# Layer 0's folded product with K = 64 in 64x64 tiles, side columns in 64x64 tiles ahead of the inverse x step, and 64 outputs in the inverse y and forward columns steps

**Profiler page.** One profiled execution on the slowest core, in us unless ns is written; L12 is line 12 of the kernel. 1 busy time (PEld: TensorE's weight loads), 2 busy tenths in 40 slices (PEclk: granted clock), 3 DMA queues, 4 the chain that ended last, 5 costly groups with the idle time before them and its releaser, 6 DMA issues.

```text
span 1103.3 us, 49166 instructions
## 1 busy us (share of the span) xinstructions
PE 1035.3 (94%) x22676; PEld 553.7 (50%) x22676; DVE 597.0 (54%) x632; ACT 457.9 (42%) x895; POOL 162.8 (15%) x312
## 2 busy tenths in 40 slices
PE   5899999899999999899999999899999999999985
PEld 2555555555455445555555554634443434466653
DVE  5577888655555556655556666311221333277754
ACT  3345655323334334223334443233444343556525
POOL 2022212011111111011111111111212112121100
PEclk9899999999999999999999999999999999999999
DMA  9288888479888888589889888477776555100000
GB/s 321 50 206 204 207 187 222 141 206 264 250 253 260 241 225 232 161 215 263 256 258 272 253 228 238 129 172 184 187 179 141 135 131 118 33 7 2 1 2 20
DMA packets 67005, 194.50 MB, mean 176 GB/s; under 512 B 22288, under 2 KB 24848, under 8 KB 59536
## 3 DMA queue, kind: packets, MB, share of 16 engines
q1 hardware_dynamic: 54512, 138.38, 46.6%
q0 software_dynamic: 12288, 52.97, 17.8%
HBM read 138.32 MB, written 52.95 MB: 173 GB/s over the span
## 4 chain that ended last, share of the span: by engine, by line
PE 85%; DVE 6%; issue 4%; ACT 2%; SPq 2%; DMA 1%; DVEq 0%; ACTq 0%
PE psum L687 16%; PE psum L673 15%; PE psum L719 12%; PE psum L701 7%; PE psum L658 5%; PE psum L645 5%; PE psum L591 4%; PE psum L578 4%; PE psum L630 2%; PE psum L735 2%; PE psum L743 1%; SPq L404 1%; DMA wspec<-in_spec 1%; DVE wspec L1430 1%; DVE vt L1362 1%
## 5 line engine op out<-in xcount | busy, mean ns | idle before, releaser
L1145 ACT ACTIVATE x_now<-psum,conv_bias 128x512 f32<-128x512 f32 x256 | 156.7, 687 | 377.9 <-PE psum L701 289.7
L1362 DVE STREAM_TRANSPOSE vt<-psum 128x1024 f32<-128x1024 f32 x64 | 126.0, 1969 | 172.1 <-PE psum L645 172.1
L1333 DVE STREAM_TRANSPOSE xt<-x_now 128x1024 f32<-128x1024 f32 x100 | 199.3, 2031 | 15.5 <-ACT x_now L1145 9.0
L1339 DVE STREAM_TRANSPOSE ft<-psum 128x1024 f32<-128x1024 f32 x50 | 100.8, 2017 | 190.7 <-PE psum L578 190.7
L687 PE MATMUL psum<-halo,conv 64*32 64x512 f32 x3072 | 188.9, 593 | 5.3 <-issue 5.2
L673 PE MATMUL psum<-halo,conv 128*128 128x512 f32 x384 | 182.3, 609 | 1.0 <-ACT x_now L1145 0.7
L515 POOL DMA_DIRECT2D activations<-x_now x192 | 94.4, 492 | 599.7 <-PE psum L687 408.4
L355 ACT ACTIVATE spec<-psum 32x128 f32<-32x128 f32 x372 | 143.5, 386 | 71.2 <-PE psum L591 67.3
L719 PEld LDWEIGHTS psum<-dft,vt 64*64 64x64 f32 x8192 | 130.0, 135 | 74.1 <-issue 72.8
L719 PE MATMUL psum<-dft,vt 64*64 64x64 f32 x8192 | 145.3, 221 | 0.8 <-issue 0.8
L673 PEld LDWEIGHTS psum<-halo,conv 128*128 128x128 f32 x384 | 67.3, 188 | 88.9 <-issue 80.1
(11 more groups left out here) (172 smaller groups left out, 796.5 us busy)
## 6 DMA issues: line engine op xcount, KB each, us to landing
halo<-activations SPq DMA_DIRECT2D x768, 132.0 KB, 3.4
activations<-x_now POOLq DMA_DIRECT2D x192, 264.0 KB, 4.1
wspec<-in_spec SPq DMA_DIRECT2D x64, 256.0 KB, 5.5
xcol<-in_xcol SPq DMA_DIRECT2D x16, 384.0 KB, 5.3
x_now<-in_ser SPq DMA_DIRECT2D x2, 1024.0 KB, 7.0
spec<-in_onehot SPq DMA_DIRECT2D x8, 256.0 KB, 5.4
wspec<-in_causal SPq DMA_DIRECT2D x8, 256.0 KB, 6.0
tower_out<-ft POOLq DMA_DIRECT2D x64, 8.0 KB, 3.5
```

What stands on the lines that cost most here:

```text
L1145: copy(x_now[:, k, 16 * u:16 * u + 16, 0:G], acc[u].rearrange("p (i j) -> p i j", j=G), ACT.Prelu, bias=conv_bias[:, l:l + 1], alpha=SLOPE ...
L1333: vec.transpose(xt[:, 32 * m:32 * m + 32, :], src).then_inc(s_xt, 1)
L1362: vec.transpose(vt[:, k].rearrange("p h r o -> p (h r) o").rearrange("p y o -> p o y"), backed.rearrange("p a b -> p (a b)").rearrange("p ...
```

**Starting point.**

| | before |
|---|---|
| median of 3 runs | 1103.02 us (1101.64 to 1108.11) |
| span of the profiled execution | 1103.3 us |
| TensorE busy | 1035.3 us (94%) |
| VectorE busy | 597.0 us (54%) |
| ScalarE busy | 457.9 us (42%) |
| folded product of layer 0 (line 658) | 67.2 us, 128 instructions |
| side columns (line 701) | 98.9 us, 1536 instructions |
| inverse y step (line 645) | 74.7 us, 2048 instructions |
| forward columns step (line 591) | 57.2 us, 3200 instructions |
| chain that ended last | TensorE 85%, VectorE 6% |

**Task.**

```python
h = concatenate([grid, x], -1) @ P_w + P_b           # 5 -> 32 channels
h = transpose(h, (0, 3, 1, 2))
for i in range(4):
    h_ft = fft.rfft2(h)
    w_c = spec_wr[i] + 1j * spec_wi[i]
    out_modes = einsum('bixy,ioxy->boxy', h_ft[:, :, :16, :16], w_c)
    spec = fft.irfft2(out_modes, s=(64, 64))
    conv = conv2d(h, conv_w[i], (1, 1), 'SAME') + conv_b[i]   # 3x3, 32 -> 32
    h = leaky(spec + conv)                            # slope 0.01
h = leaky(transpose(h, (0, 2, 3, 1)) @ Q1_w + Q1_b)
out = (h @ Q2_w + Q2_b)[..., 0]
```

**Patch.** The folded product contracts 64 instead of 96 rows: each column parity needs only three of the four window columns (36 rows of `xcol` per half of the partitions, and 28 fixed rows). Each bank gets two products, one per output half, and two banks and two halves make four 64x64 tiles. The side columns are merged to 64 outputs and moved from the end of the pair to behind the centre product; the inverse y and forward columns steps issue one matmul with 64 outputs instead of two with 32. In the pairs of layers 1 and 2, the next pair's forward rows step moves between the two row steps, and the banks are now closed by the row step. GpSimd's stores wait for other steps; `xcol` is loaded in two pieces per pair, 72 rows instead of 48; the fixed rows are 2 x 28 instead of 48 and `fold_p` is larger and lies in `halo`. The core of the diff:

```diff
 columns_forward:
                         for h in range(2):
-                            for i in range(2):
-                                k0, g = ri * MODES + 4 * kyb + 2 * h + i, 64 * h + 32 * i
-                                z = mm(columned(n)[g:g + 32, 64 * kyb:64 * kyb + 64], ft[:, k0, :], ey[:, ri, :],
-                                       start=(ri == 0), stop=(ri == 1))
+                            k0, g = ri * MODES + 4 * kyb + 2 * h, 64 * h
+                            z = mm(columned(n)[g:g + 64, 64 * kyb:64 * kyb + 64],
+                                   ft[:, k0:k0 + 2, :].rearrange("p k c -> p (k c)"), ey[:, ri, :],
+                                   start=(ri == 0), stop=(ri == 1))
 columns_back:
-                    for h in range(2):
-                        for cg in range(2):
-                            g = 64 * il + 32 * h
-                            z = mm(backed[g:g + 32, cg, 256 * ri:256 * ri + 256],
-                                   iy[64 * cg:64 * cg + 64, m, 32 * h:32 * h + 32],
+                    for cg in range(2):
+                        g = 64 * il
+                        z = mm(backed[g:g + 64, cg, 256 * ri:256 * ri + 256], iy[64 * cg:64 * cg + 64, m, :],
...
-            def convolve_first(T, u):
+            def convolve_first(T, v):
                 k, p = T % 2, T % PAIRS
                 if T > 0:
-                    pe.wait_ge(s_x, evicted(T - 1, u))
-                if u == 0:
-                    pe.wait_ge(s_xcol[k], 16 * (p // 2 + 2))
-                mm(acc[u], conv0[:, u // 2, :], xcol[0:96, k, HALF * u:HALF * u + HALF], start=True, stop=False,
-                   skip_group_check=True)
+                    pe.wait_ge(s_x, evicted(T - 1, v + 2))
+                if v == 0:
+                    pe.wait_ge(s_xcol[k], 32 * (p // 2 + 2))
+                for f in range(2):
+                    for h in range(2):
+                        u, s = v + 2 * h, f ^ h
+                        z = mm(acc[u][64 * s:64 * s + 64, :], conv0[64 * f:64 * f + 64, h, :],
+                               xcol[64 * f:64 * f + 64, k, HALF * u:HALF * u + HALF], start=True, stop=False,
+                               skip_group_check=True)
 convolve_columns:
-                pe.wait_ge(s_seg, 2 * (T - PAIRS) + 2)
                 pe.wait_ge(s_side[T % 2], halo_loads(T))
-                for r in range(2):
-                    for f in range(2):
-                        for h in range(2):
-                            s, u = 1 - f ^ h, v + 2 * h
-                            g = 32 * (2 * s + (r ^ h))
-                            z = mm(acc[u][g:g + 32, :], edge_x[l - 1][64 * f:64 * f + 64, h, r, :],
+                for f in range(2):
+                    for h in range(2):
+                        s, u = 1 - f ^ h, v + 2 * h
+                        z = mm(acc[u][64 * s:64 * s + 64, :],
+                               edge_x[l - 1][64 * f:64 * f + 64, h, :, :].rearrange("p a n -> p (a n)"),
...
 first_pair (layer 0):
                 spectral(T, 0)
-                convolve_first(T, 2)
+                spectral(T, 1)
                 spectral(T, 2)
-                convolve_first(T, 3)
-                spectral(T, 1)
                 rows_forward(T + 1)
                 spectral(T, 3)
 pair (layers 1 and 2):
                 for u in units(T):
                     convolve_centre(T, u)
+                convolve_columns(T, 0)
+                convolve_columns(T, 1)
                 for part in range(4):
                     spectral(T, part)
                 convolve_rows(T, 0)
+                rows_forward(T + 1)
                 convolve_rows(T, 1)
-                rows_forward(T + 1)
-                convolve_columns(T, 0)
-                convolve_columns(T, 1)
 last_pair (layer 3): the same move of the side columns ahead of spectral
 store (GpSimd), what each of the four pieces waits for, from layer 1 on:
-                    elif i == 2:
-                        pool.wait_ge(s_fx, P + 2)
-                    elif i == 3:
-                        pool.wait_ge(s_acc, 4 * P + 2)
+                    elif P % PAIRS == 0:
+                        pool.wait_ge(s_cols if i > 1 else s_seg, 2 * (P - PAIRS) + 1 + i % 2)
+                    elif i > 1:
+                        pool.wait_ge(s_seg, 2 * (P - PAIRS) + i - 1)
+                    elif i == 1:
+                        pool.wait_ge(s_half, 2 * P + 2)
                     else:
-                        pool.wait_ge(s_seg, 2 * (P - PAIRS) + 1 + i)
+                        pool.wait_ge(s_cols, 2 * (P - PAIRS) + 2)
```

More of the change, by code:

```diff
@@ L31 @@
 GROUPS = 2 * 4 * MODES
-XCOL = 48
+XROWS, FIXED = 36, 28
 TAIL = [("ident", 128), ("w_attn", 128), ("hl", 256), ("hl_b", 1), ("wq", 256), ("wk", 64), ("wv", 64),
@@ L115, in build @@
         edge_y = [conv[:, l, 256:320].rearrange("p (a n) -> p a n", a=2) for l in range(NL - 1)]
-        edge_x = [conv[:, l, 320:448].rearrange("p (v a n) -> p v a n", v=2, a=2) for l in range(NL - 1)]
+        edge_x = [conv[:, l, 320:448].rearrange("p (h a n) -> p h a n", h=2, a=2) for l in range(NL - 1)]
         corner = [conv[:, l, 448:512].rearrange("p (a n) -> p a n", a=2) for l in range(NL - 1)]
         fold_w = sb("fold_w", [128, 4, 128])
-        fold_p = sb("fold_p", [128, 4, 96])
-        conv0 = sb("conv0", [96, 2, 128])
+        tail_small = sb("tail_small", [128, 320])
+        conv0 = sb("conv0", [128, 2, 64])
         proj = sb("proj", [128, SERIES, 4, C])
@@ L125, in build @@
         halo = sb("halo", [128, 2, 2, HALO])
+        fold_p = halo[:, 0, 0, TOP:TOP + 1024].rearrange("p (a h n) -> p a h n", a=4, h=2)
         xt = sb("xt", [128, 2 * G, C])
@@ L158, in build @@
         s_free = [sem("s_free0"), sem("s_free1")]
+        s_open = sem("s_open")
         s_seg = sem("s_seg")
+        s_cols = sem("s_cols")
         s_half = sem("s_half")
@@ L172, in build @@
         s_spec_dve = sem("s_spec_dve")
-        s_w = sem("s_w")
+        s_w = [sem("s_w0"), sem("s_w1"), sem("s_w2"), sem("s_w3")]
         s_neg = sem("s_neg")
@@ L208, in build @@
         uT = spare_p[0:64, 512:1024].rearrange("p (m n) -> p m n", m=4)
-        spare_f = flat(fold_p, "p a n -> p (a n)")
+        spare_f = tail_small
         away = spare_f[:, 0:256].rearrange("p (m n) -> p m n", m=4)
@@ L397, in _ @@
                     sp.dma_start(dft[:], dft_d).then_inc(s_dft, 16)
-                    for dst, src in ((fold_w[:], fold_w_d), (fold_p[:], fold_p_d),
+                    for dst, src in ((fold_w[:], fold_w_d), (fold_p, fold_p_d),
                                      (proj[:], proj_d)):
@@ L403, in load_weights @@
                 n = GROUPS // PIECES
-                sp.dma_start(wspec[:, n * q:n * q + n], spec_d[l, :, n * q:n * q + n]).then_inc(s_w if l > 0 else s_first, 16)
+                sp.dma_start(wspec[:, n * q:n * q + n], spec_d[l, :, n * q:n * q + n]).then_inc(s_w[q // 4] if l > 0 else s_first, 16)
             def load_columns(p):
-                sp.dma_start(xcol[0:XCOL, p % 2], xcol_d[p]).then_inc(s_xcol[p % 2], 16)
+                for f in range(2):
+                    sp.dma_start(xcol[64 * f:64 * f + XROWS, p % 2], xcol_d[p, f]).then_inc(s_xcol[p % 2], 16)
             def load_halo(T):
@@ L429, in _ @@
             for k in range(2):
-                sp.dma_start(xcol[XCOL:96, k], fixed_d).then_inc(s_xcol[k], 16)
+                for f in range(2):
+                    sp.dma_start(xcol[64 * f + XROWS:64 * f + 64, k], fixed_d[f]).then_inc(s_xcol[k], 16)
             load_columns(0)
@@ L588, in columns_forward @@
                         for h in range(2):
-                            for i in range(2):
-                                k0, g = ri * MODES + 4 * kyb + 2 * h + i, 64 * h + 32 * i
-                                z = mm(columned(n)[g:g + 32, 64 * kyb:64 * kyb + 64], ft[:, k0, :], ey[:, ri, :],
-                                       start=(ri == 0), stop=(ri == 1))
+                            k0, g = ri * MODES + 4 * kyb + 2 * h, 64 * h
+                            z = mm(columned(n)[g:g + 64, 64 * kyb:64 * kyb + 64],
+                                   ft[:, k0:k0 + 2, :].rearrange("p k c -> p (k c)"), ey[:, ri, :],
+                                   start=(ri == 0), stop=(ri == 1))
                 z.then_inc(s_fy, 1)
             def fold_weights():
-                for a in range(4):
-                    z = mm(spare[0:96, 0:128], fold_p[:, a, :], fold_w[:, a, :], start=(a == 0), stop=(a == 3))
+                for h in range(2):
+                    for a in range(4):
+                        for f in range(2):
+                            at, s = 64 * f, f ^ h
+                            z = mm(spare[at:at + 64, 64 * h:64 * h + 64], fold_p[:, a, h, at:at + 64],
+                                   fold_w[:, a, 64 * s:64 * s + 64], start=(a == 0), stop=(a == 3),
+                                   skip_group_check=True)
                 z.then_inc(s_fold, 1)
@@ L641, in columns_back @@
```

(113 more changed lines are left out.)

**After the run.** Run time went up by 1.5%.

| | before | after |
|---|---|---|
| median of 4 runs each | 1103.39 us (1101.64 to 1108.11) | 1121.79 us (1116.59 to 1124.21) |
| ratio, after to before | | 1.015 (95% interval 1.0112 to 1.0188) |
| span of the profiled execution | 1103.3 us | 1114.7 us |

What follows compares the result with a forecast made beforehand. TensorE, busy 94% of the span, was taken as the bound, with VectorE the next limit in layer 0. Layer 0 -5, layers 1 and 2 -8, layer 3 -2: 1103 - 15, rounded up for waits to 1090 us, range 1078 to 1103.

Steps and rivals of the forecast that it cites:

- save no time; moving them only reorders: Side columns: they fill the array in either form, so 64x64 tiles and the move were given no saving.
- TensorE has no gap: Layers 1 and 2: TensorE was taken to run without idle time, in the kernel before.
- Half the instructions, 0.25 us less a pair: Inverse y and forward columns steps, layers 1 and 2: 2.04 us together, about 0.25 us less a pair expected.
- 8 off: Layers 1 and 2: about 0.25 us less a pair over 32 pairs, -8 us.
- VectorE to leave 5 us of that: Layer 0: 1.7 to 2.0 us saved on TensorE, only about 0.35 us a pair arriving; 15 pairs, -5 us.
- 9.25 at the least: Layer 0: VectorE's 7.91 us, the 1.19 us start and 0.15 us handover keep the loop from about 9.25 us down.
- my strongest way to slower: Side copies needed about 3.5 us into a pair; 1 us delay beyond slack in 45 pairs gives about 1135 us.
- the outcome that I had given least chance: Whole kernel: slower 0.09, against faster by over 1% 0.50 and within 1% 0.41.

**Why the prediction was wrong.**

I forecast 1090 us, and the kernel took 1121.8 us. The main cause is the new order of TensorE's steps in layers 1 to 3 (side columns ahead of the inverse x step, the next pair's forward rows step between the two row steps), which I had priced at nothing. With the old order put back (side columns last, forward rows behind both row steps, stores as before) and the folded product and the 64-wide tiles kept, the kernel took 1099.0 us, ratio 0.9987 (0.9957 to 1.0018) to the kernel before instead of 1.0150 (1.0112 to 1.0188). With GpSimd's stores going out early in both, the old order made 1.0002 (0.9967 to 1.0037) and the new one 1.0150.

- The side columns "save no time; moving them only reorders": this is the step that failed, in layer 3 as well as in layers 1 and 2.
  - In layer 3 the side columns used to run while ScalarE and VectorE read out the bank of the front step ahead of them. Moved away, they leave TensorE waiting at the inverse y step, 0.75 to 1.4 us more in each of nine pairs. From the start of these nine front steps to the next step's start it is 14.2 to 14.3 us together in the three traces with the new order in layer 3 and 6.0 us in the five with the old one: 8.3 us. With layer 3 alone in the old order, layer 3 fell from 257.4 to 250.8 us and the median to 1115.3 us (ratio 1.0126, 1.0077 to 1.0175, which overlaps the changed kernel's).
  - In layers 1 and 2 TensorE stops inside steps, waiting for no other engine, and in the new order more often. "TensorE has no gap" there had been a misreading of the kernel before: its pairs exceed the undisturbed 13.73 us by 15.5 us in all, with seven stalls over 1 us from one weight load to the next. In the changed kernel they exceed 13.93 us by 19.3 us, with ten; with the old order put back, by 5.9 us, with two. A single trace tells this only roughly: the four with the new order in these layers have 14.3 to 21.2 us, the four with the old one 5.9 to 15.5 us. The times are clearer: with the old order in layer 3 alone the ratio is 1.0126 (1.0077 to 1.0175), with it in layers 1 and 2 too, the stores still early, 1.0002 (0.9967 to 1.0037), and with the stores as before 0.9987 (0.9957 to 1.0018).
  - All ten stalls of the changed kernel, and the seven of the kernel before, end 1.3 to 1.7 us after a 16 KB packet of the instruction queue has landed. I read this as TensorE running out of instructions; that reading rests on this regularity, on the runs with more and fewer instructions, and on the number of packets, one for about 254 of TensorE's weight loads and matmuls (153 for 38,872 after, 179 for 45,352 before). The Trainium skill's page "Advanced Engine Details and Errata", section "ISA Cache", puts an instruction cache line at 16 KB, 256 instructions. The size and the number of the packets agree with it. Why a fetch comes late more often when the side columns stand ahead of the inverse x step, I have not shown. Moving the stores later went with 5.0 us less of that excess, moving them earlier in the old order with 4.7 us more, but the times of those runs (1.0103, 1.0033 to 1.0173; 1.0002, 0.9967 to 1.0037) don't set the pacing apart from none.
- "Half the instructions, 0.25 us less a pair" in the inverse y and forward columns steps: wrong as a mechanism. In an undisturbed pair the two take 2.10 us instead of 2.04, with half the instructions, so the number of instructions did not limit them: inverse y stays at 1.02 us (1.01 before), and forward columns rise from 1.03 to 1.08 us. The undisturbed pair rose from 13.73 to 13.94 us, 6 us in 30 pairs where I had taken 8 off. What fits all four combinations of tile width and order is the number of changes of tile form in a pair: the old order with narrow tiles has four (128x128, 64x64, 64x32, 128x32) and 13.73 us; the other three have five and 13.89 to 13.94 us. No run changed that number alone. The Trainium skill's page "TensorEngine Tiling (Array Packing)", section "Key Properties", says that changing the tiling mode drains TensorE; the traces agree, with 1.00 us for the forward rows step ahead of a 64x64 step and 0.86 us ahead of a 64x32 one.
- Fewer instructions do pay, elsewhere than I said: in the new order the kernel with 32-wide tiles took 1137.0 us, 15 us more than with 64-wide ones, most of it in layer 0 (148.1 against 138.3 us) and layer 3 (264.0 against 257.4 us), not in the steps themselves. In the old order, with the folded product kept, the two widths are not set apart (ratio 1.0027, 0.9993 to 1.0061, against 0.9987, 0.9957 to 1.0018).
- Layer 0, where the folded product was to be halved and VectorE to leave 5 us of that: the mechanism was right, but the number agrees by luck. Ahead of the forward rows step TensorE waits in nine pairs, up to 2 us each, for `xt`, which VectorE transposes, and in five for `spec`, which ScalarE copies out of the forward columns step's bank and which I had left out. The undisturbed period is 8.90 us, where I had said 9.25 at the least, so 15 pairs would have gained about 10 us against the 9.60 us of before; 3.9 us of waits that no other engine ended, none before, took part of that back, and 5.3 us were left. That is also the best of five traces with the changed folded product and 64-wide tiles: they lie between 138.3 and 145.3 us around before's 143.6, mean 142.1 us, so about 1.5 us arrives. The fold put the parts of the inverse x step together, and TensorE stops inside that burst, again behind an instruction packet; with the folded product alone changed (old order, 32-wide tiles) the kernel took 1104.9 us, no gain, and layer 0 153.1 us.
- The side columns' input copies arriving too late, my strongest way to slower, did not happen: no idle time at all before the side columns (0.0 us of 768 instructions). The copies had been needed 10.0 us into a pair, not about 9, and are needed 3.6 us into it now. So slower, the outcome that I had given least chance, came by another cause.
- The range, 1078 to 1103 us: the errors of layers 1, 2 and 3 all point the same way, so the time ended 19 us above its upper end.

**What to carry to other kernels.**

A step that seems to cost only its own time may be the cover under which another engine empties a bank; before it is moved, look at what the next step waits for and at what ends in the meantime. An engine that is busy nearly all the time need not be limited by its streaming (TensorE was busy for 98% of layer 2 after): look inside its steps for stops that no engine ended ("issue"), and hold them against the packets of the instruction queue. In this kernel bursts of many short matmuls are where that shows; spreading them between long ones, or halving their number, can be worth more than the busy time of the step suggests.

**What I had not expected of the hardware.**

- A step of TensorE stops in its middle, for 1.1 to 2.3 us from one weight load to the next in layers 1 and 2 (0.43 us is usual), and up to 3.45 us in layer 0 of the kernel in which the folded product alone was changed, and goes on 1.3 to 1.7 us after a 16 KB instruction packet ends. Such packets take about 1.2 us while the DMA engines are 86 to 90% busy (means over layers 1 and 2: 1.16 us before, 1.21 us after, 1.12 us with the old order), so it is not mainly that one packet takes longer. The inverse x step, which stands ahead of most of these stalls, passes its 128 weight loads and 128 matmuls in 2.0 us; an estimate from these rows: a packet that starts with this step lets TensorE go on 1.2 + 1.3 to 1.7 us later, which is late.
- Sixteen instructions of 64 outputs take as long as 32 of 32 outputs in the inverse y step: 1.02 against 1.01 us in undisturbed pairs.
- A step of 64x32 tiles takes 0.14 to 0.16 us longer ahead of a 64x64 step than ahead of one of its own form (forward rows 1.00 against 0.86 us, side columns of 32 outputs 1.88 against 1.72 us). With 0.05 us more in the 64-wide forward columns, one such change more in a pair comes to 0.2 us, 6 us over 30 pairs.
